# One projection of queries and keys per batch, dealt to the head groups by DMA

### What does this kernel compute?

```python
# x: (4, 512, 128), ctx: (4, 154, 128)
def attention(Q, K, V, ...):
    q = (Q @ Wq.T + bq).reshape(4, 512, 16, 8).transpose(0, 2, 1, 3)
    k = (K @ Wk.T + bk).reshape(4, 154, 16, 8).transpose(0, 2, 1, 3)
    v = (V @ Wv.T + bv).reshape(4, 154, 16, 8).transpose(0, 2, 1, 3)
    scores = einsum('bhqd,bhkd->bhqk', q, k) / sqrt(8)
    attn = softmax(where(mask == 0, -inf, scores))
    return einsum('bhqk,bhkd->bhqd', attn, v).transpose(0, 2, 1, 3).reshape(4, 512, 128) @ Wo.T + bo
x = x + attention(layernorm(x), ctx, ctx, ...)
x = x + experts_and_shared(layernorm(x))     # top 2 of 16 experts, softmax gates, plus a shared SwiGLU
```

### Which lines change?

Batch 0 stays as it was. For batches 1 to 3 the keys, and then the queries, of all 16 heads are projected once per batch, with weights whose 128 columns stand once each (`whole_weights` copies them out of the repeated ones). ScalarE writes the rounded part, VectorE the remainder, for all 128 channels, into `k_part` and `q_part`; SyncE then issues, for each of the four units, three DMAs that copy 32 partitions of the rounded part or the remainder to the three places of `k_stack` or `qs`. Keys and queries of batch 1 are projected in units 1 and 2 of batch 0; those of batches 2 and 3 in units 0 and 1 of the batch ahead. The load of `wr` is now issued after the copies for batch 1, behind the zero fill, and the store to `w_dram` stands behind the copies for batch 2.

```diff
@@ SyncE
-            sp.dma_start(wr[:, :, :], w_up.rearrange("e p n -> p e n")).then_inc(ld_d, 16)
             sp.wait_ge(pool_cleared, 1)
             sp.dma_start(slot_dram.rearrange("(p a s) n -> p a (s n)", p=P, s=FILL),
                          zero[:, :].unsqueeze(1).to_broadcast([P, TILES // FILL, FILL * XW])).then_inc(zeroed, 16)
+            def deal_keys(b):
+                sp.wait_ge(k_all_lo, b)
+                for g in range(NG):
+                    sp.wait_ge(ksl_done, NG * (b - 1) + g + 1)
+                    for i, part in enumerate((0, 0, 1)):
+                        sp.dma_start(k_stack[32 * i:32 * i + 32, g, :],
+                                     k_part[32 * g:32 * g + 32, part, :].bitcast(F32)).then_inc(k_dealt[g], 16)
+            def deal_queries(b):
+                sp.wait_ge(q_all_lo, b)
+                for g in range(NG):
+                    sp.wait_ge(st_mm, 5 * (NG * (b - 1) + g + 1))
+                    for i, part in enumerate((0, 1, 0)):
+                        sp.dma_start(qs[32 * i:32 * i + 32, g, :].bitcast(F32),
+                                     q_part[32 * g:32 * g + 32, part, :].bitcast(F32)).then_inc(q_dealt[g], 16)
+            deal_keys(1)
+            deal_queries(1)
+            sp.dma_start(wr[:, :, :], w_up.rearrange("e p n -> p e n")).then_inc(ld_d, 16)
+            deal_keys(2)
+            deal_queries(2)
...
             sp.wait_ge(biased, 16)
             sp.dma_start(w_dram.rearrange("e p n -> p e n"), wr[:, :, :]).then_inc(w_kept, 16)
+            deal_keys(3)
+            deal_queries(3)
@@ VectorE
+            def all_keys_low(b):
+                dve.wait_ge(k_all_hi, b)
+                dve.scalar_tensor_tensor(out=k_part[:, 1, :], in0=ps[:, Q_, 0:SKP], scalar=vec[:, V_KALL:V_KALL + 1],
+                                         in1=k_part[:, 0, :].bitcast(F32), op0=ALU.add,
+                                         op1=ALU.subtract).then_inc(k_all_lo, 1)
...
-                    if next2:
-                        key_stack(b, g + 2)
+                    if b == 0 and g < 2:
+                        key_stack(g + 2)
+                    if b == 0 and g == 2:
+                        all_keys_low(1)
+                    if 0 < b < B - 1 and g == 1:
+                        all_queries_low(b + 1)
...
-                    if next2:
-                        q_stack(b, g + 2)
+                    if b == 0 and g < 2:
+                        q_stack(g + 2)
+                    if b == 0 and g == 2:
+                        all_queries_low(1)
+                    if 0 < b < B - 1 and g == 0:
+                        all_keys_low(b + 1)
@@ GpSimd
             def key_stacks(b, m):
-                reach(pool, k_stack_done, b, 4, m + 1)
+                if b + m // NG == 0:
+                    pool.wait_ge(k_stack_done, m + 1)
+                else:
+                    pool.wait_ge(k_dealt[m % NG], 48 * (b + m // NG))
...
+            def whole_weights():
+                pool.wait_ge(wk_split, 2)
+                for whole, parts in ((wk_all, (wk_hi, wk_lo)), (wq_all, (wq_hi, wq_lo))):
+                    for i, part in enumerate(parts):
+                        pool.tensor_copy(whole[:, i, :].rearrange("p (g c) -> p g c", g=NG),
+                                         part[:, :].rearrange("p (g s c) -> p g s c", g=NG, s=4)[:, :, 0, :]
+                                         ).then_inc(whole_done, 1)
...
+                    if b == 0 and g == 0:
+                        whole_weights()
-                    if g == 1 and b < B - 1:
+                    if g == (b == 0) and b < B - 1:
                         context_low(b + 1)
@@ ScalarE
+            def all_keys_high(b):
+                act.wait_ge(k_all_mm, b)
+                for dealt in k_dealt:
+                    reach(act, dealt, 0, 0, 48 * (b - 1))
+                act.activation(k_part[:, 0, :], ps[:, Q_, 0:SKP], ACT.Identity,
+                               bias=vec[:, V_KALL:V_KALL + 1]).then_inc(k_all_hi, 1)
...
@@ TensorE
+            def all_keys(b):
+                pe.wait_ge(ctx_split, b + 1)
+                pe.wait_ge(whole_done, 4)
+                if b == 1:
+                    pe.wait_ge(qs_done, NG)
+                else:
+                    pe.wait_ge(q_all_lo, b - 1)
+                split_mm(ps[:, Q_, 0:SKP], wk_all[:, 0, :], wk_all[:, 1, :], c_hi[:, 0:SKP], c_lo[:, 0:SKP]).then_inc(k_all_mm, 1)
+            def all_queries(b):
+                pe.wait_ge(k_all_lo, b)
+                pe.wait_ge(xlo_done, b + 1)
+                tok = slice(S * b, S * b + S)
+                split_mm(ps[:, Q_, :], wq_all[:, 0, :], wq_all[:, 1, :], x_hi[:, tok], x_lo[:, tok]).then_inc(q_all_mm, 1)
...
             def score_rows(b, m, step):
...
-                if b or m or step >= 2:
-                    reach(pe, qs_done, b, 4, m + 1)
+                if b + m // NG:
+                    pe.wait_ge(q_dealt[m % NG], 48 * (b + m // NG))
+                elif m or step >= 2:
+                    pe.wait_ge(qs_done, m + 1)
@@ TensorE, batch(b), inside the loop over g
                     scores(b, g, 2)
-                    if next2:
-                        keys(b, g + 2)
+                    if b == 0 and g < 2:
+                        keys(g + 2)
+                    if 0 < b < B - 1 and g == 1:
+                        all_queries(b + 1)
...
                     scores(b, g, 4)
+                    if b == 0 and g == 2:
+                        all_queries(1)
                     if next1:
                         score_rows(b, g + 1, 3)
-                    if next2:
-                        queries(b, g + 2)
+                    if b == 0 and g < 2:
+                        queries(g + 2)
+                    if 0 < b < B - 1 and g == 0:
+                        all_keys(b + 1)
...
                     for t in range(1, 5):
                         weighted(b, g, t)
+                    if b == 0 and g == 1:
+                        all_keys(1)
                     if next2:
                         score_rows(b, g + 2, 0)
```

More of the change, by code:

```diff
@@ L72 @@
 V_BQ, V_BK, V_B1, V_B11 = 0, 4, 8, 12
-V_END = 16
+V_QALL, V_KALL = 16, 17
+V_END = 18
 CW = SKP + P
@@ L193, in build @@
         c_hi, c_lo = sa("c_hi", [P, CW], F32R), sa("c_lo", [P, CW], F32R)
-        k_part, k_stack = sa("k_part", [P, 2, SKP], F32R), sa("k_stack", [P, 2, SKP])
+        wq_all, wk_all = sa("wq_all", [P, 2, D], F32R), sa("wk_all", [P, 2, D], F32R)
+        k_part, k_stack = sa("k_part", [P, 2, SKP], F32R), sa("k_stack", [P, NG, SKP])
         ks, ksl = sa("ks", [P, NH, SKP], F32R), sa("ksl", [P, NG, HG, 32], F32R)
@@ L244, in build @@
          x2_done, tx_mm, xgt_done, meta_done, gate_mm, lin_mm, esilu_done, eh_done,
-         ey_mm, yo_done, out_done, stored, ld_wk, ld_wq, ld_xr, ld_cr, ld_wr, pool_cleared, bias_done, wlo_done, scaled, routing_set, wk_split, biased, w_kept, y_summed, ld_d, ln_eps, half_set, kl_picked, bo_added, q_half, qs_half, mpad_done, q_first) = (sem(n) for n in (
+         ey_mm, yo_done, out_done, stored, ld_wk, ld_wq, ld_xr, ld_cr, ld_wr, pool_cleared, bias_done, wlo_done, scaled, routing_set, wk_split, biased, w_kept, y_summed, ld_d, ln_eps, half_set, kl_picked, bo_added, q_half, qs_half, mpad_done, q_first, k_all_mm, k_all_hi, k_all_lo, q_all_mm, q_all_hi, q_all_lo, whole_done) = (sem(n) for n in (
             "ld_x ld_c ld_w ld_m ld_ctx ld_b zeroed dve_step cleared scanned "
@@ L252, in build @@
             "silu_done h_done w2_mm x2_done tx_mm xgt_done meta_done "
-            "gate_mm lin_mm esilu_done eh_done ey_mm yo_done out_done stored ld_wk ld_wq ld_xr ld_cr ld_wr pool_cleared bias_done wlo_done scaled routing_set wk_split biased w_kept y_summed ld_d ln_eps half_set kl_picked bo_added q_half qs_half mpad_done q_first").split())
+            "gate_mm lin_mm esilu_done eh_done ey_mm yo_done out_done stored ld_wk ld_wq ld_xr ld_cr ld_wr pool_cleared bias_done wlo_done scaled routing_set wk_split biased w_kept y_summed ld_d ln_eps half_set kl_picked bo_added q_half qs_half mpad_done q_first k_all_mm k_all_hi k_all_lo q_all_mm q_all_hi q_all_lo whole_done").split())
+        k_dealt, q_dealt = ([sem(f"{n}_dealt{g}") for g in range(NG)] for n in "kq")
         ld_f = [sem(f"ld_f{par}") for par in range(2)]
@@ L561, in other_lows @@
                 last.then_inc(wlo_done, 1)
[L563 to L568, removed]
-                                         op0=ALU.add, op1=ALU.subtract).then_inc(k_stack_done, 1)
@@ L571, in q_stack, with key_stack @@
[L571 to L575, removed]
-                                         op0=ALU.add, op1=ALU.subtract).then_inc(qs_done, 1)
+            def key_stack(m):
+                dve.wait_ge(k_part_done, m + 1)
+                dve.scalar_tensor_tensor(out=k_stack[:, m, :], in0=ps[:, key_bank(0, m), 0:SKP],
+                                         scalar=vec[:, V_BK + m:V_BK + m + 1], in1=k_part[:, m % 2, :].bitcast(F32),
```

(104 more changed lines are left out.)

### Where does the old version spend its time?

The page is one execution under the profiler, slowest core; times in us unless marked ns, Lnnn a source line. Parts: engine busy times, 40 slices in busy tenths (PEclk is TensorE's granted clock), DMA queues, the critical chain, the costliest instruction groups (busy, mean ns, idle before and its releaser), DMA issues.

```text
span 285.2 us, 5905 instructions
## 1 busy us (share of the span) xinstructions
PE 260.6 (91%) x1741; PEld 199.8 (70%) x1753; DVE 205.1 (72%) x724; ACT 149.6 (52%) x316; POOL 147.4 (52%) x244
## 2 busy tenths in 40 slices
PE   7889899999899998999998989999999999999930
PEld 7754556556565665665645568898999999999920
DVE  2888566676857878878786598954377877887782
ACT  2545787665666657665665644313155545555500
POOL 3485725665334433458740744673046666666660
PEclk9999999999999999999999999999999999999985
DMA  6999980939893000001100110117846959788366
GB/s 199 385 359 396 404 328 3 110 40 116 239 391 144 1 2 0 0 3 37 39 2 0 47 32 19 58 47 213 236 122 208 296 161 280 259 227 267 72 244 221
DMA packets 28494, 44.25 MB, mean 155 GB/s; under 512 B 2752, under 2 KB 16064, under 8 KB 28464
## 3 DMA queue, kind: packets, MB, share of 16 engines
q1 hardware_dynamic: 21808, 36.57, 38.5%
q0 software_dynamic: 6656, 7.31, 11.9%
HBM read 27.05 MB, written 14.73 MB: 146 GB/s over the span
## 4 chain that ended last, share of the span: by engine, by line
PE 79%; DVE 10%; DMA 4%; issue 3%; ACT 2%; POOL 2%; POOLq 0%; DVEq 0%; SPq 0%; ACTq 0%
PE ps L1490 7%; PE ps L1496 7%; PE ps L1507 7%; PE ps L1208 7%; PE ps L1236 7%; PE ps L1250 6%; PE ps L1419 5%; PE ps L1246 4%; DVE mpad L595 4%; PE ps L1152 4%; PE ps L1206 4%; PE ps L1154 4%; PE ps L1153 4%; PE ps L1220 3%; PE ps L1264 2%
## 5 line engine op out<-in xcount | busy, mean ns | idle before, releaser
L595 DVE TENSOR_REDUCE mpad<-ps 128x2 f32<-128x312 f32 x128 | 55.7, 476 | 23.7 <-PE ps L1208 23.2
L950 POOL DMA_INDIRECT result_rows<-yo,dest x47 | 45.1, 959 | 36.1 <-DVE yo L797 35.5
L823 POOL TENSOR_SCALAR ks<-k_stack,cst 128x160 fp32r<-128x160 f32 x64 | 30.0, 483 | 52.7 <-DVE k_stack L567 52.6
L1015 ACT ACTIVATE pf<-ps 128x512 f32<-128x512 f32 x80 | 46.3, 598 | 14.0 <-PE ps L1250 10.7
L877 POOL DMA_INDIRECT slot_rows<-xr,slot x32 | 31.3, 979 | 22.8 <-issue 22.1
L1208 PE MATMUL ps<-ks,qs 96*128 96x312 f32 x128 | 40.9, 381 | 0.7 <-DVE mpad L595 0.4
L1236 PE MATMUL ps<-qs,ks 128*128 128x512 f32 x64 | 32.9, 517 | 0.5 <-ACT pf L1015 0.5
L1139 ACT ACTIVATE e_s<-ps,wu 128x128 f32<-128x128 f32 x62 | 19.4, 364 | 21.8 <-PE ps L1490 21.8
L1507 PE MATMUL ps<-wd,e_h 128*128 (+1 forms) x188 | 28.6, 276 | 0.6 <-DVE yo L797 0.6
L1208 PEld LDWEIGHTS ps<-ks,qs 96*128 96x128 f32 x128 | 24.1, 193 | 5.5 <-issue 2.9
L1507 PEld LDWEIGHTS ps<-wd,e_h 128*128 128x128 f32 x188 | 24.7, 192 | 0.8 <-issue 0.8
(11 more groups left out here) (195 smaller groups left out, 593.3 us busy)
## 6 DMA issues: line engine op xcount, KB each, us to landing
wu<-w_biased SPq DMA_DIRECT2D x31, 322.0 KB, 4.7
wr<-w_up SPq DMA_DIRECT2D x1, 5152.0 KB, 25.3
w_biased<-wr SPq DMA_DIRECT2D x1, 5152.0 KB, 16.7
slot_rows<-zero SPq DMA_DIRECT2D x1, 3120.0 KB, 27.3
xg<-slot_rows SPq DMA_DIRECT2D x12, 260.0 KB
wd<-w_down SPq DMA_DIRECT2D x1, 2048.0 KB, 12.3
xo<-result_rows SPq DMA_DIRECT2D x3, 512.0 KB, 5.0
xs<-bor POOLq DMA_DIRECT2D x1, 1024.0 KB, 11.3
```

The lines of the kernel that those rows point to most:

```text
L595: dve.tensor_reduce(mpad[:, m % 2, step // 2 * 2 + i, 96 + 2 * a:98 + 2 * a], ps[:, KS_ + i, 0:2 * SKM].rearrange("p (c k) -> p c k", c=2) ...
L823: pool.tensor_scalar(ks[:, HG * (m % 4) + j, :], k_stack[:, m % 2, :], cst[:, C_SELM + j:C_SELM + j + 1], cst[:, C_SELO + j:C_SELO + j + 1 ...
L950: pool.indirect_dma_start(out=result_dram[:, :], out_offset=bass.IndirectOffsetOnAxis(ap=dest[:, n:n + 1], axis=0), in_=yo[:, n % RO, :], ...
L1015: act.activation(pf[:, n % RP, :], ps[:, ST_ + n % 2, :], ACT.Exp, scale=DK ** -0.5).then_inc(exp_done, 1)
```

### How long did it take before?

| | before |
| --- | --- |
| time, median of 3 runs | 286.72 us (286.5 to 286.85) |
| span of the profiled execution | 285.2 us |
| busy in the span: TensorE, its weight loads | 260.6 us (91%), 199.8 us (70%) |
| busy: VectorE, ScalarE, GpSimd | 205.1 us (72%), 149.6 us (52%), 147.4 us (52%) |
| 68 to 101 us, two thirds through the attention: TensorE, VectorE, ScalarE, GpSimd busy | 31.80, 24.98, 20.98, 14.00 of 33 us |
| 101 to 134 us: the same four | 31.83, 26.88, 20.31, 16.68 of 33 us |
| granted TensorE clock, 0 to 175 us | 1.00 |
| share of the chain that ended last: TensorE, VectorE, DMA | 79%, 10%, 4% |

### Faster or slower?

The kernel now needs 6.9% more time.

The changed kernel took 307.33 us (305.81 to 312.13, four runs) beside 286.79 us for the kernel before, a ratio of 1.069 with an interval of 1.067 to 1.072: 7% slower, where 278.5 us had been forecast.

The account below looks back on a forecast made before the run. TensorE was taken to set the pace in the attention stage: 286.7 - 18.2 (projections) + 6 (lost filler) + 2 (batch 1's copies) + 2 (late w_up) = 278.5 us, range 271 to 285.

Parts of the forecast that it names:

- TensorE sets the pace, so removed matmuls are gained: Attention stage, 68 to 101 us: TensorE is busy 31.80 of 33 us, so nine fewer query and key projections save 18.2 us.
- lost filler: After each fourth score block TensorE waits for VectorE's maxima without the query projection: up to 0.7 us per projection, 6 us back.
- Batch 1's copies stall TensorE for some 2 us: Before batch 1's first scores: copies made close to use, while the bias addition to x fills the DMA engines, cost 2 us.
- The late load of w_up costs 2 us: GpSimd before batch 1's key stacks: w_up, queued behind batch 1's copies to about 52 us, arrives late, costing 2 us.
- The path to the slower side: w_up takes 25 us, GpSimd stands still, copies crawl, stalls cost 6 + 5 beside 10.7 us lost filler: 290 us; slower 0.09.

### Why was the prediction wrong?

**The main cause.** The change made the kernel 20.5 us slower (307.33 beside 286.79 us) chiefly because TensorE stands still for 11.2 us until the copied queries of the first unit of batch 1 land, and because a second stall, GpSimd waiting for the late load of w_up, lies ready behind the first. Cured together (copies interleaved by unit, and w_up loaded at the start) they gave back 11.7 us, to 295.62; cured singly, 1.8 us for w_up (305.49) and nothing for the copies (307.58). Of the remaining 8.7 us, the copies in good order cost 3.6, in two units of batches 0 and 1: TensorE still waits 0.8 us for the first queries, and a unit later 1.4 us for work of GpSimd that a key copy of 6.8 us had delayed, with a low clock behind it. The other 5.0 have nothing to do with copies: with all of them left out the kernel still took 292.06 us, beside 287.03. The whole-batch projections themselves are 2.4 of the 5.0 (without them 289.64); the last 2.6 go, as far as traces can show it, with VectorE operations that were slower beside GpSimd's earlier key stacks.

**"TensorE sets the pace, so removed matmuls are gained": the step that failed.** The prediction took 18.2 us off for nine projections fewer and put 6 back for lost filler, some 12 us gained. With the copies left out, so that they cost nothing, the nine fewer made the kernel 5.0 us slower. Three things were wrong with it.

- The size. It multiplied listed durations, 0.397 us per query matmul. The timeline of the kernel before shows such matmuls starting 0.23 to 0.24 us apart: a listed duration is a latency that overlaps with the next. So three are worth 0.7 us and not 1.19. In the kernel without copies TensorE is busy 252.1 us, 8.5 less than before and not 18.2. The Trainium skill, "TensorE: Matmul & The Clock Gate", section "Back-to-back issue gap", says that the spacing and not the duration of one matmul matters for throughput; the trace agrees, with its 0.23 us.
- The place. The query projection stood between the last score rows and the turn of their maxima. In one unit of batch 2 that stretch takes 1.27 us with it and 1.28 without, because VectorE's maxima end then, and nine other units agree to 0.01 us. The prediction saw that filler would be lost and put back 0.7 us of 1.19; in fact all 0.7 of 0.7 were filler.
- The new place. The whole-batch query projection stands in the second unit of the batch ahead for batches 2 and 3, and in the third unit of batch 0 for batch 1, between scores that had no wait to cover it. The three units that hold it took 9.10, 9.75 and 9.73 us with copies left out, and 8.39, 9.04 and 9.30 where the projections were left out as well. Fewer projections in an unsheltered place cost more than many in a sheltered one.

The limit of it is measured: with no query or key projection at all in batches 1 to 3, copies left out too, the kernel took 289.64 us, 0.9% above before. There was little to win on projections: six units became 0.15 to 0.34 us shorter, 1.6 us in all, and five others lost more than that. The trace of before showed the better part of it: the unit of batch 3 that starts at 145.20 us holds no projection and takes 9.03 us, and its counterpart in batch 2, from 108.78 us, with keys and queries projected, takes 9.03 us too; in the first TensorE waits for VectorE where the second projects. Why the kernel without projections is even slower is read from traces alone: GpSimd, with no keys to wait for, makes its key stacks earlier, and VectorE's operations beside them are slower (a cast 0.52 instead of 0.17 us, a pair of operations of 128x64 0.86 instead of 0.36, in all seven places where a key stack ran beside that pair and in none of the 25 others). Row maxima stand behind these operations, and the four units concerned became 0.4, 0.4, 1.0 and 1.5 us longer. The Trainium skill, "SBUF — State Buffer", section "SBUF: two separate sides", describes a port pair that VectorE and GpSimd lock against each other; the traces agree with that as far as they go, and no run moved the key stacks alone.

**"Batch 1's copies stall TensorE for some 2 us".** The prediction counted this for the bias addition to x filling the DMA engines. The place was right and the size was off: TensorE idled 11.2 us, and then ran five microseconds at a granted clock of 0.53, mostly the 1.2 GHz level of the two, so that the unit, from its first score matmul to that of the next, took 22.07 instead of 9.17 us. Two parts were missed. SyncE issues its copies one after another, twelve key copies in 8.85 us; the queries were read out at 45.5 us (VectorE's last readout), but their first copy was issued at 50.9, behind twelve key copies of which nine were for later units. Then it took 7.0 us to land beside the bias addition to x, where copies elsewhere take 2.0. With that addition cut to a sixteenth (and w_up loaded at the start) the wait was 5.5 us; with the copies interleaved by unit it was 0.8. The Trainium skill, "DMA: Bandwidth & Descriptors", section "Issuing engines are not separate DMA queues", says that DMAs from all engines share the same 16 DMA engines and interleave; the 7.0 us beside 2.0 agree with it.

**"The late load of w_up costs 2 us".** In the changed kernel that is about right, 1.8 us at most, but by luck: TensorE's stall a few units earlier leaves little that waits for the load. The prediction had the load issued at about 52 us and landed by 77; it was issued at 66.75 and landed at 82.9, because SyncE was still busy with the 24 copies of batch 1, the last three of which wait for scores behind that stall. With the copies interleaved by unit the stall was gone, and the load, issued at 64.16 us, held GpSimd for 18.6 us; the unit behind it took 22.79 us. The prediction added the two stalls as independent terms; each hid the other.

**The path to the slower side** that the prediction named, 290 us, had the right parts: the load, the crawling copies, the lost filler. It was priced too low: in its sum the projections still gained 7.5 us and the stalls cost 11, where the runs showed a loss of 5.0 without any copies and stalls of 15.3 (11.7 and 3.6).

### What carries over to other kernels?

Before counting an engine's work as gain, find in the trace a unit that already lacks it and compare the lengths; here one such unit, 9.03 us with projections and without, showed a gain of zero. Price a run of matmuls by the distance of their starts, and look at what the engine waits for next: work in front of a wait is free, and moving it to where nothing waits makes it cost. When DMAs take over work that an engine did by writing directly, count the issuing queue as a serial engine, put first what is needed first, and after curing one stall look again for the next, because the chain of waits does not show what a stall hides: here 16.14 us of it were worth 1.8.

### What did the runs show of the hardware that was not expected?

SyncE took 1.77 to 1.89 us to issue three copies of 20 or 64 KB one behind the other, and 8.1 to 8.9 us for twelve of 20 KB, some 0.6 to 0.74 us each; three copies of 64 KB issued beside an accumulating DMA of 1 MB took 4.2 to 4.35 us. A copy of 64 KB inside the chip's buffer landed in 2.0 us in most places and in 7.0 us beside that accumulating DMA. While TensorE idled 11.2 us its granted clock fell, and for the first 5 us of work it was 0.53; a matmul of 96x312 took 0.65 instead of 0.41 us. A pair of VectorE operations of 128x64 took 0.86 us beside GpSimd's key stacks and 0.36 everywhere else.
